# Keys, values, heads and projection weights of a two-layer gated attention kernel, loaded in an earlier stage

## What was changed

The rooms of attention's first set of keys, flat keys and values move into an object `Lent` that lives longer than one stage. In layer 1 it exists from the projection on: the projection's SyncE loads the first unit's flat keys, stacked keys and values (5 MB in all) after its own first loads, and attention loads only the first unit's queries. In both layers the output projection's weight is loaded into the first set's value room during attention's last unit, which uses the second set. In layer 1 the heads of the first 512 tokens are loaded then too. Layer 1's attention has 3 rooms for its finished jobs in place of 5.

```diff
-def project(nc, ph, c, st, splits, early, begun):
+def project(nc, ph, c, st, splits, early, begun, lent=None, unit=None):
...
             if not begun:
                 st.begin(sp, early)
+            if lent is not None:
+                lent.load_keys(sp, unit)
             for g, (s, b, j) in enumerate(plan.at):
...
+class Lent:
+    def __init__(self, ph, c, name, early):
+        self.KS = ph.sb("keys0", [P, GH, TC], F32R)
+        self.KN = ph.sb("keysn0", [P, TC], F32R)
+        self.VS = ph.sb("values0", [P, TC // P, P])
+        self.early = early
+        self.heads = ph.sb("heads", [P, GH, BLK]) if early else None
+        self.flat_in, self.stack_in, self.wo_in, self.y_in = (
+            c["keep"].sem(f"{name}_{x}") for x in ("flat_in", "stack_in", "wo_in", "y_in"))
+    def weight(self):
+        return self.VS[:, :, :].rearrange("p (c t) f -> p c (t f)", c=GH)
+    def load_keys(self, sp, unit):
+        n = unit.keys // 2
+        sp.dma_start(self.KN[:, 0:unit.keys].bitcast(F32), unit.k_src[unit.row, :, 0, :]).then_inc(self.flat_in, DMA)
+        for row, half in enumerate((0, 1, 0)):
+            for k0 in (0, n):
+                sp.dma_start(self.KS[row * HD:(row + 1) * HD, :, k0:k0 + n].bitcast(F32),
+                             unit.k_src[unit.row, :, half, k0:k0 + n].rearrange("(h d) n -> d h n", d=HD)
+                             ).then_inc(self.stack_in, DMA)
+        for k0 in (0, n):
+            sp.dma_start(self.VS[:, k0 // P:(k0 + n) // P, :],
+                         unit.v_src[unit.row, k0:k0 + n, :].rearrange("(t p) f -> p t f", p=P)
+                         ).then_inc(self.stack_in, DMA)
+    def load_out(self, sp, y, w_out):
+        sp.dma_start(self.weight(), w_out.rearrange("(c p) n -> p c n", p=P)).then_inc(self.wo_in, DMA)
+        if self.early:
+            sp.dma_start(self.heads[:, :, :], y[0:NG, :, 0:BLK].rearrange("g p n -> p g n")).then_inc(self.y_in, DMA)
+def attention(nc, name, c, units, lent, behind):
...
-    RING, SC, DEEP = 3, 3, 5
+    RING, SC, DEEP = 3, 3, 5 if any(u.causal for u in units) else 3
     ROWS = GH * QB // P
     with Phase(nc, name) as ph:
-        KS = [ph.sb(f"keys{b}", [P, GH, KEYS], F32R) for b in range(BUFS)]
+        KS = [lent.KS, ph.sb("keys1", [P, GH, KEYS], F32R)]
         QS = [ph.sb(f"queries{b}", [P, GH, T], F32R) for b in range(BUFS)]
-        VS = [ph.sb(f"values{b}", [P, KEYS // P, P]) for b in range(BUFS)]
-        KN = [ph.sb(f"keysn{b}", [P, KEYS], F32R) for b in range(BUFS)]
+        VS = [lent.VS, ph.sb("values1", [P, KEYS // P, P])]
+        KN = [lent.KN, ph.sb("keysn1", [P, KEYS], F32R)]
...
-        flat_in = [ph.sem(f"flat_in{b}") for b in range(BUFS)]
-        stack_in = [ph.sem(f"stack_in{b}") for b in range(BUFS)]
+        flat_in = [lent.flat_in, ph.sem("flat_in1")]
+        stack_in = [lent.stack_in, ph.sem("stack_in1")]
...
                 for piece in range(FLAT):
-                    load_flat(sp, 0, piece)
+                    if piece or not lent.early:
+                        load_flat(sp, 0, piece)
                 for piece in range(STACK):
-                    load_stack(sp, 0, piece)
+                    if 6 <= piece < 9 or not lent.early:
+                        load_stack(sp, 0, piece)
...
+                    if m == plan.last_of[-2] + 3:
+                        sp.wait_ge(valued, m)
+                        for d in range(DEEP):
+                            sp.wait_ge(y_out[d], DMA * len(range(d, N_JOBS // B, DEEP)))
+                        lent.load_out(sp, *behind)
...
-        wo = ph.sb("wo", [P, C, D])
+        wo = lent.weight()
...
-        yin = [[ph.sb(f"yin{n}{s}", [P, C, BLK]) for s in range(2)] for n in range(len(yT))]
+        yin = [[lent.heads if lent.early and s == 0 else ph.sb(f"yin{n}{s}", [P, C, BLK]) for s in range(2)]
+               for n in range(len(yT))]
...
-        y_in = [ph.sem(f"y_in{u}") for u in range(len(PARTS))]
+        y_in = [lent.y_in if lent.early and u < 2 else ph.sem(f"y_in{u}") for u in range(len(PARTS))]
...
-                load_y(0)
-                sp.dma_start(wo[:, :, :], w_out.rearrange("(c p) n -> p c n", p=P)).then_inc(wo_in, DMA)
-                load_y(1)
+                if not lent.early:
+                    load_y(0)
+                if not lent.early:
+                    load_y(1)
                 sp.dma_start(bo[:, :], b_out.partition_broadcast(P)).then_inc(bo_in, DMA)
                 load_res(0)
...
-                        pe.wait_ge(wo_in, DMA)
+                        pe.wait_ge(lent.wo_in, DMA)
...
-        attention(nc, "attn0", c,
-                  [unit for u in range(UNITS)
-                   for unit in (Unit(T, True, queries, keys, values, y_self, u),
-                                Unit(TC, False, cross_queries, cross_keys, cross_values, y_cross, u))])
-        out_stage(nc, "out0", c, (y_self, y_cross), L0_xattn_Wp, L0_xattn_bp, c["tanhg"][:, 0:1], x, x1, xn1,
-                  L0_ffn_Ws, L0_ffn_bs, logits)
+        with Phase(nc, "lent0") as ph:
+            lent = Lent(ph, c, "lent0", False)
+            attention(nc, "attn0", c,
+                      [unit for u in range(UNITS)
+                       for unit in (Unit(T, True, queries, keys, values, y_self, u),
+                                    Unit(TC, False, cross_queries, cross_keys, cross_values, y_cross, u))],
+                      lent, (y_self, L0_xattn_Wp))
+            out_stage(nc, "out0", c, lent, (y_self, y_cross), L0_xattn_Wp, L0_xattn_bp, c["tanhg"][:, 0:1], x, x1, xn1,
+                      L0_ffn_Ws, L0_ffn_bs, logits)
...
-        with Phase(nc, "proj1") as ph:
-            tokens = Source(x1, T, D, True, [(L1_xattn_Wq, L1_xattn_bq, l1_queries)], [], False)
-            st = Projections(nc, ph, c, "proj1", [tokens], [0, 0, 0, 0], 2)
-            project(nc, ph, c, st, {(0, 0): (-1, 0)}, [(0, 0)], False)
-        attention(nc, "attn1", c, [Unit(TC, False, l1_queries, l1_keys, l1_values, y1, u) for u in range(UNITS)])
-        out_stage(nc, "out1", c, (y1,), L1_xattn_Wo, L1_xattn_bo, c["tanhg"][:, 1:2], x1, out, xn3,
-                  L1_ffn_Wr, None, logits)
+        with Phase(nc, "lent1") as outer:
+            lent = Lent(outer, c, "lent1", True)
+            units = [Unit(TC, False, l1_queries, l1_keys, l1_values, y1, u) for u in range(UNITS)]
+            with Phase(nc, "proj1") as ph:
+                tokens = Source(x1, T, D, True, [(L1_xattn_Wq, L1_xattn_bq, l1_queries)], [], False)
+                st = Projections(nc, ph, c, "proj1", [tokens], [0, 0, 0, 0], 2)
+                project(nc, ph, c, st, {(0, 0): (-1, 0)}, [(0, 0)], False, lent, units[0])
+            attention(nc, "attn1", c, units, lent, (y1, L1_xattn_Wo))
+            out_stage(nc, "out1", c, lent, (y1,), L1_xattn_Wo, L1_xattn_bo, c["tanhg"][:, 1:2], x1, out, xn3,
+                      L1_ffn_Wr, None, logits)
...
```

More of the change, by code:

```diff
@@ L617, in ends @@
         return j if self.jobs[j].last == m else None
-def attention(nc, name, c, units):
+class Lent:
[26 more added lines that the diff above has]
+def attention(nc, name, c, units, lent, behind):
     plan = Plan(units)
@@ L969, in _, with out_stage @@
                             invert(plan.ends(m - 2 - piece), piece)
-def out_stage(nc, name, c, yT, w_out, b_out, gate, res, dst, xn_dst, w_router, b_router, logits):
+def out_stage(nc, name, c, lent, yT, w_out, b_out, gate, res, dst, xn_dst, w_router, b_router, logits):
     C, TB, J, SLOTS = D // P, BLK // P, T // BLK, 4
@@ L1000, in out_stage @@
         lg = ph.ps("lg", (P, TILES, E))
-        (wo_in, bo_in, wr_in, y_sum, product, bank_read, summed, stats_ready, var_ready, std_ready, rstd_ready, xn_ready,
+        (bo_in, wr_in, y_sum, product, bank_read, summed, stats_ready, var_ready, std_ready, rstd_ready, xn_ready,
          turned, xT_ready, routed, copied, cleared) = (
-            ph.sem(x) for x in ("wo_in", "bo_in", "wr_in", "y_sum", "product", "bank_read", "summed", "stats_ready",
+            ph.sem(x) for x in ("bo_in", "wr_in", "y_sum", "product", "bank_read", "summed", "stats_ready",
                                 "var_ready", "std_ready", "rstd_ready", "xn_ready", "turned", "xT_ready", "routed",
                                 "copied", "cleared"))
-        y_in = [ph.sem(f"y_in{u}") for u in range(len(PARTS))]
+        y_in = [lent.y_in if lent.early and u < 2 else ph.sem(f"y_in{u}") for u in range(len(PARTS))]
         res_in = [ph.sem(f"res_in{i}") for i in range(BLOCKS)]
```

## The computation

```python
x = x + jnp.tanh(g_xattn[0]) * _L0_xattn_ref(_layernorm(x, axis=-1), ctx_512, ...)
x = x + jnp.tanh(g_ffn[0]) * _L0_ffn_ref(_layernorm(x, axis=-1), ...)
x = x + jnp.tanh(g_xattn[1]) * _L1_xattn_ref(_layernorm(x, axis=-1), ctx_512, ctx_512, ...)
x = x + jnp.tanh(g_ffn[1]) * _L1_ffn_ref(_layernorm(x, axis=-1), ...)
# L0_xattn: y = causal self-attention of x + cross-attention to ctx; y @ Wp + bp
# L1_xattn: cross-attention to ctx alone; concat @ Wo + bo
# ffn: softmax router, each expert takes its top k tokens, W1, gelu, W2, scatter-add
```

## The kernel as it stood

| what | value |
| --- | --- |
| three timed runs, median (lowest to highest) | 4007.39 us (4001.15 to 4008.57) |
| profiled execution: its time | 4000.16 us |
| its span in the trace | 3998.4 us |
| mean granted TensorE clock | 0.958 of full speed |
| busy: TensorE, VectorE, ScalarE, GpSimd | 3688.1, 2501.5, 2061.4, 1773.0 us |
| DMA, mean over the span | 121 GB/s |

### Its profile

How to read it: one execution, slowest core, us unless ns; L and a number is a source line. 1 busy time by engine, 2 the same in 40 slices (tenths; PEclk the granted TensorE clock), 3 DMA queues, 4 the chain that set the end, 5 groups by cost and what they waited for, 6 DMA issues and landing times. The chain is left out here.

```text
span 3998.4 us, 74993 instructions
## 1 busy us (share of the span) xinstructions
PE 3688.1 (92%) x30244; PEld 2586.1 (65%) x30244; DVE 2501.5 (63%) x2873; ACT 2061.4 (52%) x3649; POOL 1773.0 (44%) x876
## 2 busy tenths in 40 slices
PE   8999699999999998769996699999998759999998
PEld 6777466666666664469985355555554448888886
DVE  4444778788887884666654777777773553433442
ACT  3222366666666664156662366666665144444442
POOL 0000387778778776011110588888886011111110
PEclk9999799999999999879998799999999879999999
DMA  7666724442442432546653523323211423343341
GB/s 234 228 230 227 178 69 104 104 103 74 106 109 74 106 74 90 182 136 218 209 168 129 146 75 79 80 76 78 77 39 66 165 98 113 112 118 118 108 115 38
DMA packets 289886, 485.19 MB, mean 121 GB/s; under 512 B 23104, under 2 KB 121920, under 8 KB 287552
## 3 DMA queue, kind: packets, MB, share of 16 engines
q1 hardware_dynamic: 273312, 440.39, 37.0%
q0 software_dynamic: 14752, 40.38, 4.3%
q10 hardware_dynamic: 1536, 0.40, 0.1%
HBM read 350.67 MB, written 130.02 MB: 120 GB/s over the span
## 5 line engine op out<-in xcount | busy, mean ns | idle before, releaser
L897 ACT ACTIVATE attn_probs<-attn_low 128x512 f32<-128x512 f32 (+1 forms) x2368 | 1234.3, 595 | 462.7 <-PE attn_low L808 347.2
L938 DVE TENSOR_REDUCE attn_parts<-attn_mx 128x4 f32<-128x2048 f32 x538 | 1232.6, 2291 | 361.5 <-PE attn_mx L780 359.5
L759 POOL TENSOR_TENSOR attn_psums<-attn_psums,attn_probs 128x1024 f32<-128x1024 f32 x536 | 1275.7, 2380 | 65.7 <-ACT attn_probs L897 0.4
L808 PE MATMUL attn_low<-attn_queries,attn_keys 97*128 97x256 f32 (+1 forms) x4736 | 913.3, 310 | 11.7 <-DMA attn_queries<-attn_topT 5.8
L808 PEld LDWEIGHTS attn_low<-attn_queries,attn_keys 97*128 97x128 f32 x4736 | 656.8, 189 | 369.3 <-ACT attn_probs L897 186.7
L825 PE MATMUL attn_low<-attn_probs,attn_values 128*32 128x256 f32 x9472 | 628.5, 383 | 1.4 <-ACT attn_probs L897 1.4
L1622 DVE TENSOR_TENSOR ring_low<-ring_raw,ring_high 128x2048 fp32r<-128x2048 f32 x128 | 293.1, 2292 | 206.9 <-ACT ring_high L1579 206.9
L756 POOL TENSOR_TENSOR attn_psums<-attn_probs 128x1024 f32<-128x1024 f32 x88 | 209.8, 2385 | 366.0 <-ACT attn_probs L897 366.0
L825 PEld LDWEIGHTS attn_low<-attn_probs,attn_values 128*32 128x32 f32 x9472 | 247.4, 109 | 182.4 <-ACT attn_probs L897 1.8
L1536 PE MATMUL ffn_up<-ffn_xH,ring_high 128*128 128x256 f32 (+1 forms) x1024 | 347.7, 340 | 2.7 <-DVE ffn_xL L1628 2.7
L1536 PE MATMUL ffn_up<-ffn_xH,ring_low 128*128 128x256 f32 (+1 forms) x1024 | 348.1, 340 | 0.0
(11 more groups left out here) (180 smaller groups left out, 4425.1 us busy)
## 6 DMA issues: line engine op xcount, KB each, us to landing
ring_raw<-in_L_ffn_W_dram SPq DMA_DIRECT2D x128, 1024.0 KB, 5.4
attn_keys<-l_cross_keys SPq DMA_DIRECT2D x96, 512.0 KB, 6.8
attn_queries<-l_queries SPq DMA_DIRECT2D x48, 512.0 KB, 4.8
l_cross_keys<-proj_high SPq DMA_DIRECT2D x64, 256.0 KB, 2.5
l_cross_keys<-proj_lowp SPq DMA_DIRECT2D x64, 256.0 KB, 3.0
l_cross_values<-proj_vout SPq DMA_DIRECT2D x64, 256.0 KB, 3.1
attn_keysn<-l_cross_keys SPq DMA_DIRECT2D x16, 1024.0 KB, 5.0
attn_values<-l_cross_values SPq DMA_DIRECT2D x32, 512.0 KB, 8.2
```

What stands on the lines that cost most here:

```text
L759: pool.tensor_tensor(ps, ps, at, ALU.add).then_inc(added, 1)
L808: mm = pe.matmul(out[:, n0:], KS[b][0:3 * HD + 1, h, kb * P:(kb + 1) * P], QS[b][0:3 * HD + 1, h, job.qb * QB + n0:(job.qb + 1) * QB], sta ...
L897: act.activation(probs[:, m % RING, i // 2, heads, n0:], sc[:, item % SC, :].rearrange("p (h q) -> p h q", q=QB)[:, :, n0:], ACT.Exp, scal ...
L938: op = dve.tensor_reduce(into, seen, AX.X, ALU.max)
```

## Timing with the edit

About level: a run takes 0.42% less time than it did.

The changed kernel takes 3993.12 us in the median of 20 runs (3988.52 to 3998.13), the kernel before 4009.34 us in the median of its 20 (4000.10 to 4016.91). The ratio is 0.9958, with a 95% interval of 0.9952 to 0.9965: of 4009 us that is 16.8 us, between 14.0 and 19.2.

A forecast was written before the change was run, and what follows sets the result against it. TensorE, 92% busy, was taken to set the pace, so only its idle ends counted: 3.2 + 6.4 + 1.0 + 2.5 - 1.5 = 11.6 us, taking 4007.4 to about 3996 us; 3988 to 4004 in 8 cases of 10.

The forecast's parts named there:

- Layer 0's output projection, 3.2 us: First output projection: with the weight already there, TensorE's first product waits only for VectorE's sum of first heads; 3.2 us won.
- Layer 1's output projection, 6.4 us: Second output projection: weight and first heads resident, so products start about when the weight load was issued; 6.4 us won.
- the residual would take nothing back: Second output projection: the residual is issued earlier too and should not take back the 6.4 us.
- Start of layer 1's attention, 1.0 us from the first maximum: TensorE's wait for flat queries is mostly off the path, beside VectorE's fence copy and GpSimd's memset; 1.0 us won.
- 2.5 us from the row of maxima: Layer 1's attention: TensorE's 4.5 us wait for a tiny transfer behind megabytes of keys and values shrinks; 2.5 us won.
- The 2 us of wait that it left: Layer 1's attention: estimated wait for the row of maxima without the keys and values ahead of it, down from 4.5 us.
- 1.5 us lost in layer 1's projection to the 5 MB: Early loads precede the projection's stores on the same queue; products before the first store hide most; 1.5 us allowed as loss.
- The rival: Layer 1's projection: SyncE's 17.58 us holds up stores, four buffers fill, TensorE stops; ends at 4012 us; no separate chance given.

## Afterwards

### Why the prediction was right, and where its sum was too small

The forecast was 3996 us, 11.6 us won; the kernel takes 3993.12 us, and the ratio of 0.9958 says 16.8 us (14.0 to 19.2). The time came closer than the gain partly by luck: the forecast started from 4007.4 us, the median of three runs, and twenty runs of the kernel before have 4009.34 us.

The main cause of the gain is the one forecast: TensorE stood idle between attention and the output projection until its first operands had landed, and now they land during attention's last unit. In layer 1 its wait before the first product falls from 13.8 to 7.1 us, and what is left is the barrier; this part alone, with everything else loaded as before, was timed at a ratio of 0.9979 (0.9970 to 0.9988), the largest of the three parts by its median. Layer 0's part alone gave 0.9983 (0.9974 to 0.9992), layer 1's early keys and values alone 0.9991 (0.9982 to 1.0). The last of these has the new rooms and lacks only the early loads of both output projections; its interval lies wholly above that of the changed kernel (0.9952 to 0.9965), so those loads carry most of the gain. Step by step:

- *Layer 0's output projection, 3.2 us, from the weight's landing to the end of the sum of the first heads: right, at the upper end.* The wait fell from 15.6 to 12.4 us, and the sum of the first heads ends it, as forecast; over all profiles it is 14.6 to 15.6 us with the weight late and 12.4 to 12.5 with it early. The forecast missed that layer 0's experts then also wait about 2.1 us less for their first gathered tokens (8.7 to 8.8 us in five profiles with the weight loaded late, 6.6 to 6.7 us in three with it early). The stretch from the first product of this projection to layer 1's projection is shorter too, 538.7 to 539.4 us in the three against 540.4 to 541.1 in the five. That it comes with this load is shown; why, is not.
- *Layer 1's output projection, 6.4 us, as weight and heads are both resident: right, 6.7 measured.* Both halves are needed: with the weight alone early the wait was still 11.1 us, ended by the heads, and the stage's last logits came 91.6 us after attention's last store, as in the kernel before (91.6 and 91.8); with both early it was 85.7 us. That the residual would take nothing back was nearly right: VectorE waits 1.47 us for it at the first tile, and the stretch from first product to last logits grew from 81.3 to 81.9 us.
- *Start of layer 1's attention, 1.0 us from the first maximum: right.* It started 0.6 to 1.0 us after the end of VectorE's fence copy in the six profiles that load the keys in attention, and 0.03 to 0.04 us after it in the two that load them early. TensorE's wait for flat queries, 14.0 us before and 11.5 us after, was indeed mostly not on the path, because VectorE's fence copy lasts as long as GpSimd's memset: the copy ended at 2214.52 us, the memset at 2214.43. The Trainium skill, SBUF — State Buffer, section "SBUF: two separate sides", says that GpSimd and those VectorE operations that take both of VectorE's ports, an fp32 copy within SBUF among them, share a pair of ports as an exclusive lock, and the later one waits out the whole instruction. By that rule a copy queued behind the memset ends right behind it; the trace agrees, with 0.09 us between the ends.
- *2.5 us from the row of maxima, a tiny transfer behind megabytes: the mechanism holds, but it was half of the story, and the sum was a little small.* With the keys and values loaded in attention the row was done 5.9 to 6.4 us after its issue (six profiles); with them loaded early, 2.0 us (two profiles). The forecast left out that TensorE waits there for the values as well: the loads of stacked keys, queries and values count on one semaphore (`stack_in`), though the scores' products read no values, and the values landed 0.5 to 0.9 us after the row. In five of the six profiles the wait before the first scores is put down to the values (4.6 to 5.2 us), and only in the first profile of before to the row (4.5 us), the one from which the forecast was made. The 2 us of wait that it left were a guess; 1.4 us remain, for VectorE's maxima. Both terms together were put at 3.5 us; the first exponent starts 3.8 to 4.7 us earlier (34.0 to 34.9 us after the stage's first issue in the six, 30.2 us in the two). How much of that lasts is less sure: the first store comes 82.4 and 87.1 us after the first issue with the keys early, 85.6 to 89.8 us with the keys late, later where the granted clock stayed longer at 0.50. The row goes out on ScalarE's queue and the values on SyncE's: the Trainium skill, DMA: Bandwidth & Descriptors, section "Queues, rings and completion order", says that a DMA engine takes turns between the queues that have work for it. By that rule the row need not stand behind all of the megabytes. The traces bear this out by less than 1 us, as the row, issued 20 us after the values, was done 0.5 to 0.9 us before they landed.
- *1.5 us lost in layer 1's projection to the 5 MB: not found.* SyncE does sit 17.58 us over the value loads there, and the first store's issue takes 7.14 us, but no wait of TensorE in that stage is for a store; ScalarE waits once for one, 1.9 us. The stage took 83.5 us with the early keys alone and 84.3 us in the changed kernel, against 83.4 and 83.6 us before; the four kernels with the new rooms and late keys took 83.8 to 84.2 us. The rival, in which the four buffers fill, TensorE stops and the kernel ends slower, falls with it.

With the measured waits the sum is 3.2 + 2.1 + 6.7 - 0.6 + 4.0 = 15.4 us, inside the interval of the timed runs. The step that failed is the sum's completeness: it lacked 2.1 us of gathered tokens, had 1.5 us of cost that no trace shows, and put the start of layer 1's attention 0.5 us too low.

The stretches don't confirm all of that sum. From layer 0's last store to the end, the changed kernel's profile is 10.3 and 13.3 us shorter than the two of before: the experts' stretch gives 1.1 of the 2.1 us, layer 1's projection takes 0.7 to 0.9 us more, the rest of its attention 0.5 us more, and the tail after layer 1's last logits takes 832.4 us against 830.5 and 830.7. So 0.7 us or more of the timed gain has no place in these profiles. Part of it may lie in the clock: in its timed runs the changed kernel has a mean granted clock of 0.955 to 0.959, the kernel before 0.953 to 0.957 over 50 runs, and runs at a higher clock are shorter. That no run separates.

The three parts timed alone add up to 6.8 + 8.4 + 3.6 = 18.8 us, which the intervals can't tell from 16.8. That the new rooms bring a small gain of their own, without any early load, is not ruled out, as no run had the rooms alone: with layer 1's weight alone early the kernel was 2 to 9.6 us faster, though in its profile the stage ended no sooner. But the kernel with the new rooms and early keys, and both output projections late, was at most 7.2 us faster (0.9982 to 1.0), so the rooms can't be the main cause.

One pair of profiles would have misled here. The first profile of before (4000.16 us) and that of the changed kernel (3992.24 us) differ by only 7.9 us, half of what the timed runs say; the second profile of the kernel before took 4007.43 us, and its excess lay in the two attentions (4.2 us in layer 0's, 3.7 us in the start of layer 1's, where TensorE's granted clock fell to a mean of 0.75 over 10 us in which the first profile has 1.00).

### What to carry to other kernels

At a boundary between stages, ask which operand of the first product lands last, and then which lands last once that one is early: loading the weight early without the heads was worth 2.7 us of wait, both together 6.7 us. Then follow the shorter wait to the end of its stage: of the 2.7 us nothing was left there in the profile, of the 6.7 us about 6. Where two loads end within a microsecond of each other, the one that a profile names for the wait is only half of the answer. The 5 MB loaded early cost nothing that these runs show, as no wait of TensorE was for a store behind them; look at the buffers between the queue and TensorE. Where a change is worth a few tenths of a per cent, profile the old kernel twice before taking the difference of two spans.

### What the runs showed of the hardware

A small copy by VectorE (128 x 128) took 6.56 us in all eight profiles, beside GpSimd's memset of one partition (6.92 us in the changed kernel), which had started 0.45 us before it.

A row of 16 packets on ScalarE's queue was done 2.0 us after its issue when SyncE's queue was idle, and 5.9 to 6.4 us after it while that queue still had keys, queries and values to move.

The unchanged kernel's executions spread over 17 us (4000.10 to 4016.91). Part of that goes with TensorE's clock, which fell to a mean of 0.75 over 10 us in one execution's attention and stayed at 1.00 in the other's. It also returns at different times after idling: in the 20 us from 40 us after layer 1's first routing counts, in which the experts' products begin, the mean granted clock was 0.76 to 0.77 in three profiles (both of the kernel before, and layer 0's weight early alone), but 0.55 to 0.64 in the five kernels that load anything of layer 1 early, though the code there is the same. The tail from the last logits to the end took 830.4 to 830.7 us in the former and 832.3 to 833.6 us in the latter. Whether the early loads shift that moment or chance did it five times was not tried.
